# A graph layer, a token mixer and eight experts in one kernel: inverse roots moved from ScalarE to GpSimd, bank copies moved within a slot, places read during a product

**Profile.** One profiled execution on the slowest core, in us unless ns is written; L12 is line 12 of the kernel. 1 busy time (PEld: TensorE's weight loads), 2 busy tenths in 40 slices (PEclk: granted clock), 3 DMA queues, 4 the chain that ended last, 5 costly groups with the idle time before them and its releaser, 6 DMA issues.

```text
span 1241.6 us, 18544 instructions
## 1 busy us (share of the span) xinstructions
PE 1081.4 (87%) x5432; PEld 667.3 (54%) x5432; DVE 867.9 (70%) x2553; ACT 587.2 (47%) x1431; POOL 664.9 (54%) x591
## 2 busy tenths in 40 slices
PE   5999958988988898979797979797978469999996
PEld 3777734545545454546464635453635336666664
DVE  4877737787887878787878797979786504454544
ACT  2454346565665656564646565656564222222220
POOL 2344445676666757777777676868683102222222
PEclk9999979999999999999999999999998679999998
DMA  9674356676766756766666666666663412243420
GB/s 270 222 246 154 137 158 176 192 215 197 206 200 193 212 168 194 206 196 194 191 208 181 207 185 195 179 202 182 197 191 114 133 39 90 90 107 98 131 73 1
DMA packets 134511, 208.88 MB, mean 168 GB/s; under 512 B 33352, under 2 KB 87116, under 8 KB 134400
## 3 DMA queue, kind: packets, MB, share of 16 engines
q0 software_dynamic: 38960, 112.32, 31.1%
q1 hardware_dynamic: 95440, 95.27, 24.8%
HBM read 177.80 MB, written 33.80 MB: 170 GB/s over the span
## 4 chain that ended last, share of the span: by engine, by line
PE 48%; DVE 19%; ACT 11%; issue 5%; DVEq 1%; DMA 1%; POOL 0%; SPq 0%; POOLq 0%; ACTq 0%
PE bank L2151 9%; PE bank L2161 8%; PE bank L740 8%; PE bank L1207 7%; DVE arena L1467 6%; PE bank L1224 6%; ACT f_dkv L1359 4%; DVE arena L1473 3%; PE bank L1206 3%; ACT f_give L1351 2%; PE bank L719 2%; DVE f_spare L1467 2%; PE bank L749 1%; PE bank L1215 1%; ACT L1359 1%
## 5 line engine op out<-in xcount | busy, mean ns | idle before, releaser
L1171 POOL DMA_INDIRECT arena<-kv_table,f_idx x336 | 423.4, 1260 | 187.4 <-issue 95.5
L1359 ACT ACTIVATE f_dkv<-bank 128x512 f32<-128x512 f32 x416 | 224.8, 595 | 112.1 <-PE bank L1207 111.9
L1467 DVE TENSOR_TENSOR arena<-arena,f_dkv 128x2048 f32<-128x2048 f32 x84 | 191.8, 2283 | 58.0 <-ACT f_dkv L1359 43.6
L1207 PE MATMUL bank<-w_side,f_attr 64*128 64x512 f32 x832 | 216.4, 595 | 0.0
L2081 POOL DMA_INDIRECT out_rows<-x_ans,x_target x32 | 50.0, 1563 | 193.8 <-DVEq L2117 188.4
L1224 PE MATMUL bank<-arena,f_give 128*64 128x256 f32 x672 | 118.7, 426 | 10.0 <-DVE f_agg_turned L1461 10.0
L1171 POOL DMA_INDIRECT f_spare<-kv_table,f_idx x80 | 104.2, 1303 | 39.0 <-issue 22.5
L1473 DVE CUSTOM_DVE_ANT_0 arena<-bank,arena 128x256 f32<-128x256 f32 x336 | 122.5, 421 | 2.9
L1351 ACT ACTIVATE f_give<-f_give,f_gate 128x64 f32<-128x64 f32 x416 | 110.2, 345 | 21.9 <-DVE f_gate L1451 21.9
L2161 PE MATMUL bank<-arena,x_mid 128*128 128x256 f32 (+2 forms) x528 | 113.0, 373 | 0.0
L2151 PE MATMUL bank<-x_cols,arena 128*128 128x489 f32 x256 | 109.1, 585 | 0.7 <-ACT x_cols L2124 0.7
(11 more groups left out here) (237 smaller groups left out, 1789.1 us busy)
## 6 DMA issues: line engine op xcount, KB each, us to landing
arena<-in_e_w SPq DMA_DIRECT2D x16, 1024.0 KB, 5.8
f_attr<-in_attr_pair SPq DMA_DIRECT2D x52, 256.0 KB
f_row<-short_rows SPq DMA_DIRECT2D x52, 252.0 KB
f_window<-parts_table SPq DMA_DIRECT2D x104, 63.0 KB
kv_table<-n_kv SPq DMA_DIRECT2D x25, 256.0 KB, 2.0
arena<-kv_table,f_idx POOLq DMA_INDIRECT x336, 4.1
parts_table<-n_parts SPq DMA_DIRECT2D x25, 192.0 KB, 1.9
slots<-n_zeros SPq DMA_DIRECT2D x16, 258.0 KB, 3.7
```

Source lines behind the costliest of these rows:

```text
L1171: g.indirect_dma_start(kv(q)[:, j, :], None, kv_table, bass.IndirectOffsetOnAxis(ap=idx[:, (q // 2) % IDS, at:at + 1], axis=0)).then_inc(r ...
L1207: nc.tensor.matmul(out_, attr[part, (n // 2) % 2, at:at + P], w[part, :], start=False, stop=True).then_inc(proj_done, 1)
L1359: a.activation(dkv[:, (n % 2) * QUAD + j, :], banks[PROJ_BANKS[j]][:, :], ACT.Silu).then_inc(silu_done, 1)
L1467: d.tensor_tensor(here, here, dkv[:, (n % 2) * QUAD:(n % 2 + 1) * QUAD, :], ALU.mult).then_inc(mul_done, 1)
```

**Old kernel.**

| what | value |
|---|---|
| time, median of 3 runs | 1243.03 us (1242.99 to 1243.61) |
| profiled execution | 1243.65 us, its span 1241.6 us |
| TensorE busy | 1081.4 us (87%) |
| VectorE busy | 867.9 us (70%) |
| GpSimd busy | 664.9 us (54%) |
| ScalarE busy | 587.2 us (47%) |
| granted TensorE clock, mean | 0.959 of full speed |

**Task.**

```python
xn = _layernorm(x)
# edge layer, per edge; dk, dv from the 64 edge attributes
dk, dv = silu(edge_attr @ Wdk.T + bdk), silu(edge_attr @ Wdv.T + bdv)
attn = silu(sum(q[dst] * k[src] * dk, axis=1)) * cosine_cutoff(edge_weight)
agg = segment_sum(v[src] * dv * attn[:, None], dst)
# mixer, 8 heads
Q, K = elu(q) + 1, elu(k) + 1
Z = 1 / (einsum(Q, K.sum) + eps)
msg = layernorm1(einsum(Q, KV, Z) @ Wm)
msg = layernorm2(relu(concat(x, msg) @ W1) @ W2)
x = x + (xn + agg @ Wo.T + bo) + (xn + msg)
# experts: top-1 routing, cumulative place in each expert's buffer, capacity 489
h = layernorm3(x)
probs = softmax(h @ gate_w + gate_b); idx = argmax(probs)
x = x + expert[idx](h) * probs[idx] * kept
```

**Modification.**

- The square roots of the three layer norms were computed by ScalarE (Sqrt) with a VectorE reciprocal behind. Now GpSimd computes (variance + eps) to the power -0.5, in two instructions for each norm and pair of tiles.
- The softmax's Exp on ScalarE becomes Tanh of half the argument, and VectorE forms (1 + t) / (1 - t) from it with three small instructions.
- On ScalarE three copies out of the mixer's bank (`cols_take`, `m_take`, `den_take`) move to the place between the first two Silus and the gate.
- VectorE reads the register values that say where the sums go (`firsts`) right behind the 128x2048 product and ahead of the scores.
- The first source indices are loaded in the node stage (at its slot `c == 8`), each kind of edge load gets its own semaphore, and the work that stood between slots -2, -1 and 0 (mixer set-up, clearing of the sums, first pair) moves into the slots. The clearing now stands in two halves behind slots -2 and -1.

The core of the diff, with empty lines left out:

```diff
@@ -280,6 +280,9 @@
                     mix.load_layer(sp)
                 if c == 5:
                     windows.store(sp, x_out)
+                if c == 8:
+                    for u in range(2):
+                        sp.dma_start(v["src_rows"][:, u, :], v["src"][0, :, u * 2 * QUAD:(u + 1) * 2 * QUAD]).then_inc(v["src_in"][u], 16)
                 if c == 6:
                     mix.load_heads(sp)
                 if c == 9:
@@ -817,10 +823,6 @@
         a.activation(self.agg[:, :, :, :].rearrange("p k c n -> p k (c n)"), self.v["agg_turned"][:, :, bass.ds(c * (2 * P), 2 * P)], ACT.Copy)\
          .then_inc(self.agg_copied, 1)
-    def sqrt(self, a, k, p):
-        a.wait_ge(self.var[k], p + 1)
-        a.activation(self.rs[:, k, :], self.rs[:, k, :], ACT.Sqrt).then_inc(self.root[k], 1)
     def keep(self, a, c):
         a.wait_ge(self.hn_ready, c + 1)
@@ -848,23 +850,19 @@
     def statistics(self, d, k, p):
         rows, taken = ((self.rows, self.m_taken), (self.o, self.o_taken), (self.xc, self.xc_ready))[k]
-        own = Own(d, self.stat[k], 0, 4, p)
+        own = Own(d, self.stat[k], 0, 2, p)
         d.wait_ge(taken, p + 1)
         d.bn_stats(self.stats[:, k, 0, :], rows[:, 0, :]).then_inc(self.stat[k], 1)
         own.n += 1
         own.link(d.bn_stats(self.stats[:, k, 1, :], rows[:, 1, :]))
         own.rest(self.idle)
-        d.bn_aggr(self.mv[:, k, 0, :], self.stats[:, k, 0, :]).then_inc(self.stat[k], 1)
-        own.n += 1
-        own.link(d.bn_aggr(self.mv[:, k, 1, :], self.stats[:, k, 1, :]))
-        d.tensor_scalar(self.rs[:, k, :], self.mv[:, k, :, 1], LN_EPS, None, ALU.add).then_inc(self.var[k], 1)
+        for c in range(2):
+            d.bn_aggr(self.mv[:, k, c, :], self.stats[:, k, c, :]).then_inc(self.var[k], 1)
     def normalise(self, d, k, p):
         src, dst = (self.rows, self.rows) if k == 0 else (self.xc, self.normed(p))
-        own = Own(d, self.norm[k], 0, 1, p)
-        d.wait_ge(self.root[k], p + 1)
-        own.link(d.reciprocal(self.rs[:, k, :], self.rs[:, k, :]))
+        d.wait_ge(self.root[k], p * 2 + 2)
         if k and self.copies:
             ready(d, self.trh_done, p)
             ready(d, self.kept, p)
@@ -876,10 +874,9 @@
     def residual(self, d, p, c, out=None):
-        own = Own(d, self.stt_own, c * 2, 3, p)
+        own = Own(d, self.stt_own, c, 2, p)
         if c == 0:
-            d.wait_ge(self.root[1], p + 1)
-            own.link(d.reciprocal(self.rs[:, 1, :], self.rs[:, 1, :]))
+            d.wait_ge(self.root[1], p * 2 + 2)
         own.link(d.scalar_tensor_tensor(out=self.o[:, c, :], in0=self.o[:, c, :], scalar=self.mv[:, 1, c, 0:1], in1=self.g2[:, :],
                                         op0=ALU.subtract, op1=ALU.mult))
         if c == 0:
@@ -903,6 +900,18 @@
+    def inverse_root(self, g, k, p, tiles=2):
+        rs = self.rs[:, k, 0:tiles]
+        g.wait_ge(self.var[k], p * 2 + tiles)
+        g.sem_inc(self.idle, 1)
+        g.tensor_scalar(rs, self.mv[:, k, 0:tiles, 1], LN_EPS, None, ALU.add).then_inc(self.root[k], 1)
+        g.wait_ge(self.root[k], p * 2 + 1)
+        g.sem_inc(self.idle, 1)
+        g.tensor_tensor(rs, rs, self.minus_half[:, 0:tiles], ALU.pow).then_inc(self.root[k], 1)
     def fetch(self, sp, p):
         ready(sp, self.xb_ready, p)
         sp.dma_start(self.xa[:, :, :], self.rows_pair(self.v["x_table"], p)).then_inc(self.xa_in, 16)
@@ -972,8 +981,11 @@
         lo, hi = self.BATCHES[n]
         w, own = hi - lo, Own(d, self.own, self.links(n) + 1)
         shown, probs = self.shown[:, 0:w, :], self.probs[:, 0:w, :]
-        best, sums = self.best[:, 0:w], self.sums[:, 0:w]
-        d.wait_ge(self.exped, n + 1)
+        best, sums, left = self.best[:, 0:w], self.sums[:, 0:w], self.place[:, 0:w, :]
+        d.wait_ge(self.half_tanh, n + 1)
+        own.link(d.tensor_scalar(left, probs, -1.0, 1.0, ALU.mult, ALU.add))
+        own.link(d.reciprocal(left, left))
+        own.link(d.scalar_tensor_tensor(out=probs, in0=probs, scalar=1.0, in1=left, op0=ALU.add, op1=ALU.mult))
         own.link(d.tensor_reduce(sums, probs, AX.X, ALU.add))
         own.link(d.reciprocal(sums, sums))
         own.link(d.tensor_tensor(probs, probs, self.widen(self.sums, w), ALU.mult))
@@ -1015,11 +1027,12 @@
     def exponents(self, a, n):
         lo, hi = self.BATCHES[n]
         w = hi - lo
         a.wait_ge(self.shifted, n + 1)
-        a.activation(self.probs[:, 0:w, :].rearrange("p t e -> p (t e)"), self.shown[:, 0:w, :].rearrange("p t e -> p (t e)"), ACT.Exp)\
-         .then_inc(self.exped, 1)
+        a.activation(self.probs[:, 0:w, :].rearrange("p t e -> p (t e)"), self.shown[:, 0:w, :].rearrange("p t e -> p (t e)"), ACT.Tanh, scale=0.5)\
+         .then_inc(self.half_tanh, 1)
@@ -1172,14 +1182,26 @@
                                          bass.IndirectOffsetOnAxis(ap=idx[:, (q // 2) % IDS, at:at + 1], axis=0)).then_inc(rows_in[q % RING], 16)
             def slot(i, r, k):
+                if real(i + RING):
+                    fetches(i)
+                if k in (-2, 6):
+                    of = (i + 2) // RQ
+                    if of < NR:
+                        pairs.inverse_root(g, 0, of)
+                    if 3 <= of < NR:
+                        pairs.inverse_root(g, 2, of - 3)
+                if k == 0 and r >= 1:
+                    pairs.inverse_root(g, 1, r - 1)
+                if k == 1 and r + 1 == NR:
+                    pairs.inverse_root(g, 2, r - 2)
                 if k == 7 and r >= 4:
                     route.scatter(g, r - 4)
-                if not real(i + RING):
-                    return
+            def fetches(i):
                 n = i + RING
                 if n % 2 == 0:
-                    g.wait_ge(half_in[(n // 2) % 2], 48 * (n // 4 + 1))
+                    g.wait_ge(idx_in[(n // 2) % 2], 16 * (n // 4 + 1))
                     g.sem_inc(tick, 1)
                 if i >= 0:
                     g.wait_ge(sum_done, sums_until(i))
@@ -1189,7 +1211,11 @@
             with g.If(g.value_load(v["near_flag"][0:1, 0:1], min_val=0, max_val=1)):
                 g.iota(count[:, :], [[1, SIDE]], base=0, channel_multiplier=0,
                        allow_small_or_imprecise_dtypes=True).then_inc(once, 1)
-                rounds(slot, RING, 0, lambda: None, lambda: None)
+                rounds(slot, RING, 0)
+                n = NR - 2
+                pairs.inverse_root(g, 1, n + 1)
+                pairs.inverse_root(g, 2, n)
+                pairs.inverse_root(g, 2, n + 1, REAL_TILES - 2 * n - 2)
                 for n in range(NR - 4, len(route.BATCHES)):
                     route.scatter(g, n)
@@ -1358,25 +1386,32 @@
                         ready(a, mul_done, q - 1)
                     a.activation(dkv[:, (n % 2) * QUAD + j, :], banks[PROJ_BANKS[j]][:, :], ACT.Silu).then_inc(silu_done, 1)
+            def clear(k):
+                a.activation(agg[:, k, :], pairs.eps[:, 0:1].to_broadcast([P, ROWS]), ACT.Copy, scale=0.0).then_inc(zero_made, 1)
             def side_work(r, k, late):
                 first, second, routes, routed = r + 1 < NR, r + 2 < NR, r >= 2, r >= 3
                 at = (k, late)
-                if at == (0, True):
-                    pairs.sqrt(a, 0, r)
-                    if r >= 1:
-                        pairs.sqrt(a, 1, r - 1)
-                    if routed:
-                        pairs.sqrt(a, 2, r - 3)
-                    if r >= 4:
-                        route.exponents(a, r - 4)
-                if at == (3, True) and not first:
-                    pairs.sqrt(a, 2, r - 2)
+                if at == (-2, True):
+                    pairs.w.heads_scalar(a, banks[5])
+                    clear(0)
+                if at == (-1, False):
+                    pairs.den_take(a, 0)
+                if at == (-1, True):
+                    clear(1)
+                if at == (0, False) and r == 0:
+                    pairs.m_take(a, 0)
+                if at == (0, True) and r == 0:
+                    pairs.den_take(a, 1)
+                if at == (0, True) and r >= 4:
+                    route.exponents(a, r - 4)
                 if at == (5, True) and not first:
                     pairs.ht_take(a, r - 2)
                 if at == (7, True) and not first:
                     route.exponents(a, r - 3)
-                if at == (2, "gives"):
+                if at == (2, False):
                     pairs.cols_take(a, r)
                 if at == (3, "first") and routed:
                     pairs.ht_take(a, r - 3)
@@ -1384,11 +1419,11 @@
                     pairs.relu(a, r, 0)
                 if at == (4, True):
                     pairs.relu(a, r, 1)
-                if at == (5, True) and first:
+                if at == (5, False) and first:
                     pairs.m_take(a, r + 1)
                 if at == (7, "first"):
                     pairs.o_take(a, r)
-                if at == (7, True) and second:
```

(89 more changed lines are left out.)

49 lines of the change are left out of this document (23 added, 26 removed).

**Forecast.** TensorE was taken to bound most of an edge-stage round, busy 53.68 of 61.00 us. The gains 36 + 6 + 3 - 2 = 43 us take 1243 to 1200 us, with a range of 1180 to 1221 us.

**Effect.** Run time went down by 1.8%.

The changed kernel took 1219.17 us (median of 4 runs, 1218.83 to 1224.63) against 1243.01 us for the kernel before. The ratio is 0.9819, with a 95% interval of 0.9804 to 0.9834: 23.8 us faster. The profiled execution took 1224.63 us, the slowest of the four.

A forecast was written before the change was run, and what follows sets the result against it.

The forecast's parts named there:

- About 3 us a round as won: Edge stage, round boundary: removing up to three 1.283 us table loads a round from the path wins 12 x 3 = 36 us.
- I take 2 us in all: Edge stage: cost of copies ahead of the gates and six more GpSimd instructions a round, GpSimd's gathers running ahead; 2 us.
- strongest way to the other side: Edge stage: GpSimd answers variances late or holds gathers back, VectorE stalls 4 us a round; 1255 us, slower given 0.04.
- 0.5 us a round, 6 us: Edge stage: emptying the mixer's bank ahead of the gate starts z's reciprocal about 1 us sooner; with earlier reads, 6 us.
- The row for that slot in the prediction: Slot behind the round's boundary: TensorE works only 4.58 of 7.60 us, at a clock of 0.89.
- Clearing the sums in pieces, 3 us: Opening of the edge stage: the 5.73 us clearing on the chain is split and partly hidden, worth 3 us.
- The tail, about nothing: Tail: loses one load but goes through GpSimd and three more small VectorE steps; about nothing.

**Why the prediction was right in the time and wrong in its reasons.**

The measured 23.8 us come from the smaller parts of the change, first of all from the move of three copies out of the mixer's PSUM bank, ahead of the gate on ScalarE. Alone in the kernel before, it gave 38.3 us (1204.2 against 1242.5 us). The reads of register values during the product gave 9.2 us and the new opening 7.4 us more. The headline of the change, table loads exchanged for inverse roots on GpSimd, took 31.6 us back: with the loads put back and all else kept, the kernel took 1187.6 us instead of 1219.2 us. These prices hold in this order. Copies and roots do not add up: where the roots were already on GpSimd, moving the copies gave only 11.1 us (1230.3 to 1219.2 us), less than the 17.8 us of reads and opening together; and where the copies stood in their old places, the exchange cost only 5.6 us (1224.7 to 1230.3 us). In neither order did the exchange gain anything.

The prediction of 1200 us, with a range of 1180 to 1221 us, held the time near its upper end. That was luck: the prediction wanted 34 us from the exchange (36 for the loads, less 2) and 6 us from copies and reads, where the runs gave -31.6 and 47.5 us. Two large errors nearly cancelled.

- **"About 3 us a round as won" by the table loads, 36 us.** This step failed, in sign as well. The loads were on the path, 3.8 us in most rounds, and they did vanish. But with the loads absent, GpSimd free of roots and the rest of the change kept, the kernel took 1182.9 us, against 1187.6 us with the loads: 4.6 us in all, or up to some 12 us, an estimate, if the three VectorE steps behind Tanh in the first of them are counted in full (7.4 us of busy time). The kernel without loads left the square root out and used VectorE's add and reciprocal in its place, so this is a price of the time, not of a usable kernel. Both kernels have the copies moved; what the loads would be worth with the copies in their old places and no roots on GpSimd, no run shows. Being on the chain of waits at one place says what is in the way there, not that nothing else stands right behind it. In the kernel without loads and roots everything else was nearly full: of 600 us, TensorE was busy for 554 and VectorE for 529, GpSimd was taken for 568 with its gaps, and VectorE waited 21.3 us for gathered rows (7.1 us in the kernel before).
- **"I take 2 us in all" for the copies' own time and six more GpSimd instructions a round, "since GpSimd's gathers run five quads ahead".** This is the second step that failed. The profile gave GpSimd 45 of 61 us, but each gather is followed by 0.30 us in which nothing else runs on it, so with its gaps it was taken for 520 of 600 us in the kernel before. The roots add 41.7 us of busy time in the whole kernel, and the gathers grew by another 28.6 us. In the changed kernel GpSimd is taken for 592 of 600 us: the lead of five quads is used up. With VectorE's add and reciprocal in place of the roots on GpSimd and everything else kept the kernel took 36.3 us less (1182.9 us); with a second pair of the same instructions behind each root it took 41.4 us more (1260.6 us). The prediction's strongest way to the other side named this mechanism, with 4 us a round, but gave it a small chance. It cost 31.6 us net of what the loads gave back.
- **"0.5 us a round, 6 us" for the copies and the reads.** The mechanism was seen for one of the three copies (the reciprocal of z starts sooner) and mis-sized. The copies, moved alone, measured 38.3 us and the reads 9.2 us. What was missed is that the bank passes all of the mixer's matmuls, so that TensorE waits for the copies: 1.30 us in the slot behind the boundary's, and then 3.32 instead of 1.95 us for the next 16 matmuls, at a granted clock of 0.57 instead of 1.00. Over the kernel TensorE's busy time fell by 15.4 us and its idle time by 22.6 us when the copies moved. The row for that slot in the prediction, 4.58 of 7.60 us busy at a clock of 0.89, was put down to the table loads, while 1.30 of TensorE's 3.0 us of idle time there ended with the copy (1.26 us were a wait for the scores).
- **Clearing the sums in pieces, 3 us.** Not confirmed as such, and too small for the part that it belongs to. The whole opening with its separate semaphores was worth 7.4 us (1204.2 to 1196.8 us, with the copies moved in both kernels). All of it is won ahead of the fourth VectorE product of the edge stage, which started at 205.9 us without and at 198.6 us with the new opening. The first started about as early (177.7 and 177.0 us), the second at 194.7 and 184.5 us. The 5.73 us of clearing left the chain of waits; how much of the 7.4 us is theirs stays open.
- **The tail, about nothing.** Right: from the last addition of sums to the landing of the experts' first rows it is 32.7 us before (970.4 to 1003.1) and 33.3 us after (950.9 to 984.2).

Why GpSimd is so close to its limit can be read from two of its instructions in the kernel before (start, length, engine, line, what; idle ahead):

```profile
658.94 0.95 POOL L1171 DMA_INDIRECT arena<-kv_table,f_idx  x1 [0.30 <-issue]
660.19 2.99 POOL L1171 DMA_INDIRECT arena<-kv_table,f_idx  x1 [0.30 <-issue]
```

The second ran beside VectorE's 128x2048 product, which started at 660.13 us and took 2.23 us. The first, undisturbed, took 0.95 us. This is no single case: of the 416 gathers of the kernel before, the 286 that no such product overlapped took 0.95 us as a mean and 1.31 us at most, and the 130 that one overlapped took 1.97 us. In the changed kernel 176 were overlapped, which goes with the 28.6 us that its gathers grew by. With the gathers' mean of 1.26 us and the 0.30 us behind each, a slot's four gathers take 6.2 of its 7.6 us. The Trainium skill, GPSIMD Engine Reference, section Specifications, says that GpSimd shares its SBUF interfaces with VectorE, with contention where a VectorE instruction has two SBUF inputs. The product is such an instruction, and the trace agrees with the rule.

**What to carry to other kernels.**

Before work is moved to an engine that is "54% busy", add what stands between its instructions (here 0.30 us behind each gather) and look at the rounds alone: that made 87% of it. Price a wait that stands on the chain by what comes next behind it, not by its own length: three loads of 1.28 us on the chain of each round were worth 4.6 us in the whole kernel, or 12 us by the highest estimate. And where one bank carries a whole side path, put its copies into the idle time ahead of a wait and not behind it: a move of three instructions, with no work saved, gave 38.3 us alone. Take such a price in more than one order before it is added to others: behind a GpSimd that was nearly full the same move gave 11.1 us.

**What the runs showed of the hardware.**

- A change of table cost its 1.28 us and little more: in the kernel before, ScalarE's scaling of the one-hot rows ended at 605.22 us, a load ran from 605.25 to 606.53 us, and the root's activation was under way at 606.54 us. The Trainium skill, ScalarE: Activation LUTs, section What ACT_TABLE_LOAD costs, gives the same 1283 ns and adds about 1380 ns of drain. No such drain shows here, and the measurement decides.
- Silu, Tanh, Relu and the copies ran from one loaded set: a single load stands in the edge stage of the changed kernel.
- A power on GpSimd over 128x2 values took 0.72 us, and the add ahead of it 0.21 to 0.25 us where nothing disturbed it, with 0.18 us between the two. The smallest instructions are not small there.
